# Two chained residual blocks on one core: another first stage, moments order and end

## The edit

Four things change; no arithmetic is added or left out, apart from unit 1's way of computing.

- **Start.** Units 1 to 3 of x are loaded in four tiles each, with a semaphore for each tile. Unit 1 is done on halves as all later units are, and `TILED` covers units 1 to 7 and 15. TensorE takes unit 0's tiles in the order 1, 0, 3, 2.
- **Weights of the 3x3.** Their load stands behind the last unit of x. VectorE's three sums and ScalarE's two copies of them stand behind unit 13's statistics and copy.
- **Moments.** Quad 2 is rectified before batch 0 is split, not after it; quads 4 and 6 after batches 3 and 6, not 2 and 4. VectorE rectifies quads 1 and 3 before batch 0, and quad 5 behind batch 3, not 4.
- **End.** Quad 5 is stored by units. Quad 7's products run in the order 2, 3, 0, 1, with quad 6's last 1x1 between them, on two pairs of PSUM banks in turn. Quad 7's last 1x1 is done for unit 15 alone and then for unit 14.

```diff
-        TILED = (2, 3, 4, U - 1)
+        TILED = (*range(1, 8), U - 1)
...
-            return {Q - 4: (SZ, SX, SZ, SX), Q - 3: (SZ, SY, SZ, SX), Q - 2: (SZ, SX, SY, SW), Q - 1: (SZ, SX, SY, SW)}.get(q, (SZ,) * CT)[c]
+            return {Q - 4: (SZ, SX, SZ, SX), Q - 3: (SZ, SY, SZ, SX), Q - 2: (SZ, SX, SZ, SX), Q - 1: (SW, SZ, SX, SY)}.get(q, (SZ,) * CT)[c]
...
             for u in range(1, XQ):
+                for c in range(CT):
+                    sync.dma_start(x[:, u, c, :], x_in[:, u, c, :]).then_inc(tile_landed(u, c)[0], 16)
+            for u in range(XQ, U):
+                if u < 2 * XQ:
+                    for c in range(CT):
+                        sync.wait_ge(*tile_landed(u - XQ, c))
+                else:
+                    sync.wait_ge(*landed(u - XQ))
                 load_x(u)
...
-                if u == 9:
-                    sync.dma_start(raw[:, CT:CT + TAPS], w0_in[:, CT:CT + TAPS]).then_inc(w0u_loaded, 16)
+            sync.dma_start(raw[:, CT:CT + TAPS], w0_in[:, CT:CT + TAPS]).then_inc(w0u_loaded, 16)
...
+            for u in (U - 6, U - 5):
+                sync.wait_ge(y_ready, u + 1)
+                sync.dma_start(out[:, u, :, :], x[:, u, :, :]).then_inc(out_stored, 16)
+            for c in range(CT):
+                sync.wait_ge(y_ready, U - 4 + c + 1)
+                sync.dma_start(out[:, U - 4:U - 2, c, :], x_quad(Q - 2, c)).then_inc(out_stored, 16)
+            finished = U - 4 + CT
+            for u, tiles in ((U - 1, (0, 2)), (U - 1, (2, 4)), (U - 2, (0, 2)), (U - 2, (2, 3)), (U - 2, (3, 4))):
...
+            evacuate1(U - 3)
+            act.wait_ge(w0u_loaded, 16)
+            nc.scalar.activation(wu0[0][:, 0:6, :].rearrange("p (a b) n -> p a b n", a=2),
...
+            evacuate1(U - 2)
+            act.wait_ge(us0_ready, 3)
+            nc.scalar.activation(flat(wu0[0][:, 6:12, :]), flat(us0[:, :, :]), ACT.Copy).then_inc(u0h_ready, 1)
...
             normalise2_first()
+            normalise2(ACT_RELU[1])
             for i in range(BATCHES):
                 turned_high(i)
-                if i == 0:
-                    normalise2(ACT_RELU[1])
-                if i == 2:
+                if i == 3:
                     normalise2(ACT_RELU[2])
-                if i == 4:
+                if i == 6:
                     normalise2(ACT_RELU[3])
...
             rectify2(0)
+            rectify2(1)
             for i in range(BATCHES):
                 turned_low(i)
-                if i in (1, 4):
-                    rectify2(1 + i // 4)
+                if i == 3:
+                    rectify2(2)
...
-                for c in range(CT if u < 2 else 1):
+                for i, c in enumerate((1, 0, 3, 2) if u == 0 else (0,)):
+                    pe.wait_ge(*tile_landed(u, c))
...
-            for k in range(4):
-                conv_m(Q - 1, k)
-            for c in range(CT):
+            conv_m(Q - 1, 2)
+            conv_m(Q - 1, 3)
+            conv_d(Q - 2, 0)
+            conv_m(Q - 1, 0)
+            for c in range(1, CT):
                 conv_d(Q - 2, c)
-            for c in range(CT):
-                conv_d(Q - 1, c)
+            conv_m(Q - 1, 1)
+            for i, k in enumerate((1, 0)):
+                for c in range(CT):
+                    conv_d_unit(i, k, c)
```

More of the change, by code:

```diff
@@ L619, in finish_tile, with evacuate_last, high_unit, finish_unit @@
                 nc.scalar.activation(x_quad(q, c), x_quad(q, c), ACT.Relu, bias=bias_y[:, 0:1]).then_inc(y_ready, 1)
-            def finish_half(k):
-                act.wait_ge(sum_ready, CT * Q + k)
-                half = x[:, U - 2 + k, CT - 1, :]
-                nc.scalar.activation(half, half, ACT.Relu, bias=bias_y[:, 0:1]).then_inc(y_ready, 1)
+            def evacuate_last():
+                act.wait_ge(m_done, 4 * (Q - 1) + 1)
+                act.wait_ge(t2l_ready, Q - 1)
+                for k in range(2):
+                    last = nc.scalar.activation(t2f[:, k * N:k * N + N], ps[:, SW, 0:N], ACT.Copy, scale=0.5)
+                last.then_inc(ta_ready, 1)
+            def high_unit(i, k):
+                act.wait_ge(unit_ready, i + 1)
+                if i == 0:
+                    act.wait_ge(d_done, CT * (Q - 2))
+                part = slice(k * N, k * N + N)
+                nc.scalar.activation(halves_t2(Q - 1)[0][:, part], t2f[:, part], ACT.Identity, bias=bias_t2[:, 0:1]).then_inc(unith_ready, 1)
+            def finish_unit(i, k):
+                for c in range(CT):
+                    act.wait_ge(sum_ready, CT * (Q - 1 + i) + c + 1)
+                    tile = x[:, U - 2 + k, c, :]
+                    nc.scalar.activation(tile, tile, ACT.Relu, bias=bias_y[:, 0:1]).then_inc(y_ready, 1)
             for c in range(CT):
@@ L1113, in unit1 @@
                     pe.wait_ge(y1_ready, u - XS + 1)
+                for i, c in enumerate((1, 0, 3, 2) if u == 0 else (0,)):
+                    pe.wait_ge(*tile_landed(u, c))
+                    last = nc.tensor.matmul(ps[:, bank, 0:N], raw[:, c, :], x[:, u, c, :], start=i == 0, stop=u == 0 and i == CT - 1)
                 if u > 0:
-                    pe.wait_ge(*landed(u))
-                for c in range(CT if u < 2 else 1):
-                    if u == 0:
-                        pe.wait_ge(x0_loaded[c], 16)
-                    last = nc.tensor.matmul(ps[:, bank, 0:N], raw[:, c, :], x[:, u, c, :], start=c == 0, stop=u < 2 and c == CT - 1)
-                if u >= 2:
                     for c in range(1, CT):
@@ L1134, in _ @@
             unit1(0)
-            unit1(1)
             pe.wait_ge(w1l_ready, 1)
-            for u in range(2, U):
+            for u in range(1, U):
                 unit1(u)
```

147 lines of the change are left out of this document (74 added, 73 removed).

## The computation

```python
def _L0_conv_ref(x, w1, b1, g1, be1, w2, b2, g2, be2, w3, b3, g3, be3, residual_scale):
    out = relu(_bn(_conv(x, w1, b1, 1, 0), g1, be1))      # 1x1, 512 -> 128
    out = relu(_bn(_conv(out, w2, b2, 1, 1), g2, be2))    # 3x3, 128 -> 128
    out = _bn(_conv(out, w3, b3, 1, 0), g3, be3)          # 1x1, 128 -> 512
    return relu(x + softplus(residual_scale)[0] * out)

def _L1_conv_ref(x, w1, w2, w3, bias1b, bias2a, bias2b, bias3a, bias3b, rscale, rbias):
    out = _conv(x, w1, 'VALID') + bias1b[0]
    out = _conv(out + bias2a[0], w2, 'SAME') + bias2b[0]
    out = _conv(out + bias3a[0], w3, 'VALID') + bias3b[0]
    return relu(out * rscale[0] + rbias[0] + x)
```

## Where the time went without the edit

| | us |
|---|---|
| median of 3 runs (281.3 to 282.41) | 281.67 |
| the profiled execution's own time | 282.2 |
| its span, first to last instruction | 280.5 |
| busy: PE / DVE / ACT / POOL | 269.4 / 236.0 / 196.2 / 32.6 |

### Its profile

How to read it: one execution, slowest core, us unless ns; L and a number is a source line. 1 busy time by engine, 2 the same in 40 slices (tenths; PEclk the granted TensorE clock), 3 DMA queues, 4 the chain that set the end, 5 groups by cost and what they waited for, 6 DMA issues and landing times.

```text
span 280.5 us, 3933 instructions
## 1 busy us (share of the span) xinstructions
PE 269.4 (96%) x1482; PEld 249.7 (89%) x1482; DVE 236.0 (84%) x379; ACT 196.2 (70%) x266; POOL 32.6 (12%) x33
## 2 busy tenths in 40 slices
PE   7999999999999998999999999999999999999990
PEld 3588886999999967978898999999999999999990
DVE  1488897999999768699899799897997997979591
ACT  3477863789768659579795854976958849283683
POOL 0000003000000049826000202002002000000000
PEclk9999999999999999999999999999999999999997
DMA  7999904100000010000000000050050130522287
GB/s 249 417 426 424 419 24 138 63 0 2 0 0 0 2 39 0 2 0 1 2 0 0 2 0 0 4 229 0 2 229 0 68 163 0 231 116 115 86 331 272
DMA packets 6818, 28.44 MB, mean 101 GB/s; under 512 B 912, under 2 KB 3472, under 8 KB 5904
## 3 DMA queue, kind: packets, MB, share of 16 engines
q1 hardware_dynamic: 6512, 27.79, 24.9%
q10 hardware_dynamic: 288, 0.40, 0.4%
HBM read 15.35 MB, written 12.85 MB: 101 GB/s over the span
## 4 chain that ended last, share of the span: by engine, by line
PE 88%; DVE 4%; ACT 3%; DMA 1%; issue 0%; ACTq 0%; SPq 0%; DVEq 0%
PE ps L1161 34%; PE ps L1147 20%; PE ps L1150 10%; PE ps L1128 8%; PE ps L1119 6%; PE ps L1232 4%; ACT x L619 2%; PE ps L1215 2%; PE ps L1209 2%; DMA x<-x_dram 1%; PE ps L1101 1%; DVE x L1002 1%; DVE x L960 1%; ACT at L536 0%; PE ps L1261 0%
## 5 line engine op out<-in xcount | busy, mean ns | idle before, releaser
L574 ACT ACTIVATE x<-x,shift 128x784 f32<-128x784 f32 x32 | 30.1, 948 | 12.7 <-DVE x L960 12.4
L960 DVE SCALAR_TENSOR_TENSOR x<-ps,scale,x 128x784 f32<-128x784 f32 x32 | 32.7, 1031 | 1.0 <-PE ps L1150 0.8
L965 DVE TENSOR_TENSOR xl<-x,xh 128x784 fp32r<-128x784 f32 x28 | 26.9, 996 | 7.8 <-ACT xh L581 7.8
L1161 PE MATMUL ps<-vh,wu0h 128*128 128x364 f32 (+1 forms) x96 | 32.2, 335 | 0.3 <-ACT vh L480 0.3
L1161 PE MATMUL ps<-vh,wu0l 128*128 128x364 f32 (+1 forms) x96 | 32.0, 333 | 0.0
L1161 PE MATMUL ps<-vh,wu1l 128*128 128x364 f32 (+1 forms) x96 | 32.0, 333 | 0.0
L1161 PE MATMUL ps<-vh,wu1h 128*128 128x364 f32 (+1 forms) x96 | 31.9, 333 | 0.0
L1002 DVE SCALAR_TENSOR_TENSOR x<-ps,scal,x 128x784 f32<-128x784 f32 x31 | 31.5, 1029 | 0.0
L1161 PE MATMUL ps<-vl,wu0h 128*128 128x364 f32 (+1 forms) x96 | 30.8, 334 | 0.0
L581 ACT ACTIVATE xh<-x 128x1568 fp32r<-128x1568 f32 x14 | 21.1, 1510 | 2.5 <-PE ps L1150 2.4
L1161 PE MATMUL ps<-vl,wu1h 128*128 128x364 f32 (+1 forms) x96 | 21.6, 333 | 0.0
(11 more groups left out here) (216 smaller groups left out, 703.2 us busy)
## 6 DMA issues: line engine op xcount, KB each, us to landing
x<-x_dram SPq DMA_DIRECT2D x15, 784.0 KB, 7.8
out_dram<-x SPq DMA_DIRECT2D x6, 1568.0 KB, 5.2
out_dram<-x SPq DMA_DIRECT2D x7, 392.0 KB, 3.7
raw<-w_dram SPq DMA_DIRECT2D x1, 1088.0 KB, 5.5
raw<-w_dram SPq DMA_DIRECT2D x1, 576.0 KB, 8.6
raw<-w_dram SPq DMA_DIRECT2D x2, 256.0 KB, 3.1
x<-x_dram ACTq DMA_DIRECT2D x2, 196.0 KB, 3.9
x<-x_dram SPq DMA_DIRECT2D x2, 196.0 KB, 4.2
```

The costliest lines, as they stand in the source:

```text
L574: nc.scalar.activation(x_quad(q, c), x_quad(q, c), ACT.Relu, bias=shift3[:, c:c + 1]).then_inc(x1_ready, 1)
L960: nc.vector.scalar_tensor_tensor(x_quad(q, c), ps[:, bank:bank + 2, 0:N], scale3[:, c:c + 1], x_quad(q, c), ALU.mult, ALU.add).then_inc(s_ ...
L965: nc.vector.tensor_tensor(pair(xl[:, c, :]), x_quad(q, c), pair(xh[:, c, :]).bitcast(F32), ALU.subtract).then_inc(xl_ready, 1)
L1161: return nc.tensor.matmul(by_row(ps[:, bank, 0:N])[:, :, a:RW - b], wu[part][:, TILE[k] + dw, :], by_row(v[:, k, :])[:, :, b:RW - a], star ...
```

## Measured

Change in run time: -1.2%.

The changed kernel takes 278.25 us (median of 4 runs, 278.17 to 278.32), the kernel before 281.61 beside it (4 runs, 281.30 to 282.41): the ratio is 0.9876, 95% interval 0.9856 to 0.9897, or 3.36 us less. The forecast was 278.2 in a range of 277.0 to 280.3. The time came out nearly where it was put. Two of the four terms did not (the weights' and the end's), and the start's had its number for a reason that is only half right.

A forecast was written before the change was run, and what follows sets the result against it. TensorE, 88% of the span, was taken to bound the long stages, and the DMA engines the very end. Terms -2.5 + 0.45 - 0.5 - 0.9 = -3.45 gave 278.75 against the profiled 282.2, 278.2 by the median; range 277.0 to 280.3.

The forecast's parts named there:

- Start: First 1x1 stage: unit 0 begins about 1.0 earlier, full pace comes sooner, the stage ends earlier; -2.5 us.
- the rule behind it: Start of the kernel: TensorE reaches full pace after 4.7 us of running behind its last idle time, at 5.9.
- the first rival: Start: full pace comes no earlier, the start gives only -0.65, total -1.6, 280.1 us; chance 0.15.
- Weights of the 3x3: End of the first stage: moved sums delay VectorE's statistics, the load stays hidden; +0.45 us, bounds 0 and +1.0.
- Moments: Moments stage: TensorE's 0.74 wait for quad 3 goes, ScalarE and VectorE bind further on; -0.5 us.
- End: End of the kernel: DMA engines can take quad 7's bytes sooner, last byte 277.6 instead of 278.6; -0.9 us.
- The third: Start: tiles load slowly, at some 230 GB/s, so unit 4 lands 4.8 late; total +1.05, 282.7 us; chance 0.03.
- The fourth: Units 1 to 4: gaps between tiles keep TensorE at half pace, making it slower; at 17, 283.5 us; chance 0.04.
- the second: Joins: the weights' sums cost their 1.0, moments and end gain nothing; total -1.5, 280.2 us; chance 0.08.

The follow-up runs named there:

- order_back: The changed kernel with unit 0's tiles in the old order 0, 1, 2, 3: 278.52 us, ratio 0.9924.
- unit7_whole: The changed kernel with unit 7 split in one instruction instead of three: 278.08 us, ratio 0.9895.
- moments_alone: The kernel before with the new order of the moments stage alone: 280.22 us, ratio 0.9957.
- end_alone: The kernel before with the change's edits of the end alone: 279.81 us, ratio 0.9935.
- warm13: The kernel before with 13 warming matmuls instead of 10 ahead of unit 0: 280.99 us, ratio 0.9989.
- fetch_moved: The kernel before with 25 and 24 warming matmuls behind two first-block stages cut in twice as many of half the columns: 280.62 us, ratio 0.9973.
- middle: The changed kernel with the 3x3's weights loaded between units 9 and 10 again, sums and copies between units 10 and 13: 279.36 us, ratio 0.9928.
- after: The changed kernel itself, first measurement and profile: 278.25 us, ratio 0.9876.
- after_again: The changed kernel once more, nothing edited: 278.22 us, ratio 0.9887.
- warm6: The changed kernel with 6 warming matmuls instead of 10 ahead of unit 0: 279.67 us, ratio 0.9933.
- whole_loads: The changed kernel with units 1 to 3 of x loaded whole, one DMA each: 278.52 us, ratio 0.9892.

## Review

### Why the prediction was right, and where it was not

- **Start, -2.5 (measured -2.54).** "Unit 0 begins about 1.0 earlier": 1.07, right, and worth nothing by itself (order_back). "I take 4.7 us of running behind the last idle time, from 1.19": 6.39 against 5.9, but the rule behind it falls: in four profiles with a pause unit 0's first load was at full pace. Without a pause the rise was early each time; with one it came as early or 3 to 5 us later. The Trainium skill's rule, which the first rival used (TensorE: Matmul & The Clock Gate, part 1: the moment differs from run to run), agrees with both kinds: without a pause, too, full pace came within the ten warming matmuls in unit7_whole (3.21 us) and only at 6.39 in the changed kernel's profile. The trace of before was one with a late rise, so the term has its size against that trace, and that it was met so closely is luck. Where the old start rises early its stage ended at 43.09 to 44.51, so the change is worth 0.4 to 2.1 there. There (moments_alone, end_alone, warm13, fetch_moved) x held TensorE at unit 1 in three of the four (0.28 to 0.59) and at unit 10 in the first two (0.86, 0.90). The tiles and the moved weights take these waits away. "TensorE binds the stage [...] until the loads bind" was right, and in the changed kernel they do bind: x is on its chain up to 34.23.
- **Weights of the 3x3, +0.45 (measured +0.88).** The failed step is the sum of what lies on VectorE's list: the 0.49 was right, the stand of 0.41 behind it had no row. And the term was priced as a cost alone: left in the middle, the weights cost 1.1 (middle; 1.76 at the stage's end, 0.48 back in the step), most of it together with a late DMA engine. The -2.5 needed this move, which the text didn't see. Nor are the two terms apart from each other, as the sum took them: from unit 13's statistics on it is VectorE's list, and not TensorE's last matmul, that sets the 3x3's beginning.
- **Moments, -0.5 (measured -0.69).** The mechanism was right: the stage alone gave 0.70 (moments_alone). The bound by ScalarE and VectorE further on took back less of the 0.74 than I put.
- **End, -0.9 (measured -1.72).** The term was worked out in bytes, and for these it holds nearly: the stream of all 16 engines ends 0.7 earlier in relation to quad 7's first product (19.0 behind it, not 19.7; the forecast had 18.8). Left out was the one DMA engine that ends behind the others in the old end (0.8 in the profile of before). With that taken away (fetch_moved), the old end is 6.04 long; against it the new one gains 1.4 and gives 0.5 to TensorE's later end: 0.9, as forecast.
- **The sum.** Three terms were missed by +0.43, -0.19 and -0.82, together -0.6. The forecast also took off 0.53 for the median, and that did not carry over: the changed kernel's profiled execution lies 0.08 under its median. These cancel, so 278.2 is closer than the working deserves. The parts' medians, too, say that the trace favoured the start's term: moments_alone and end_alone took 1.4 and 1.8 off, 3.2 of the whole 3.36, which leaves 0.2 for the start and the weights (uncertain by about 1); by the stages' rows 0.7 and 1.7, which leaves 0.95. The profiles show 1.66 for them, the forecast had 2.05. No run has these two parts without the others.
- **The rivals.** The first came to pass in no profile without a pause, and in three of seven with one. The third falls: 5 to 14 us ran at 399 GB/s with twelve loads in tiles (407 before). The table that the prediction set against these loads (the Trainium skill, DMA: Bandwidth & Descriptors, Bandwidth, Measured) is headed as for loads issued from GpSimd; SyncE issued these. The fourth falls: no wait between the tiles, no return to half pace. Of the second, only the weights' higher price came true (0.88; it had 1.0).

### What to carry to other kernels

A start that is bound by two things gives its full gain only when both are moved: here TensorE's pace and x's stream with other weights in its middle. After that, look at the chain again: what bound the stage before may no longer be on it. And before a term is worked out against one trace, see how far the runs of that kernel spread: a kernel that spreads over 2 us has something in it that is different each time, and the trace shows one case of it.

### What was not expected of the hardware

- A 16 KB transfer on an instruction queue comes 12 times in the span ("q8 instruction" in the page's third part). 98 more instructions of TensorE moved the last one from 3.8 to 13.5 us ahead of TensorE's last matmul, so it goes with TensorE's list, and its name says that it brings instructions. Each took 0.9 to 1.6 us of one of the 16 DMA engines. Under a full stream that engine stays behind until the stream pauses: in moments_alone unit 10's last sixteenth landed 2.2 us behind the middle one, and in the old end the output's last came 0.8 behind the others. It is in the changed kernel too: unit 14, whose landing at 34.23 is on the chain, had its middle sixteenth at 32.72.
- VectorE stood 0.41 us longer at one place of its list in all programs that had the same number of instructions ahead of it (after, after_again, warm6, middle, whole_loads, order_back) and not in those with two or more fewer. What it waits for is open; no run here shows it.
